# The last stage of a graph kernel: statistics of two steps in one operation, and a table of sums that starts at 1e-8

**Profile.** How to read it: one execution, slowest core, us unless ns; L and a number is a source line. 1 busy time by engine, 2 the same in 40 slices (tenths; PEclk the granted TensorE clock), 3 DMA queues, 4 the chain that set the end, 5 groups by cost and what they waited for, 6 DMA issues and landing times.

```text
span 1881.4 us, 26739 instructions
## 1 busy us (share of the span) xinstructions
PE 1276.0 (68%) x7942; PEld 981.5 (52%) x7942; DVE 1273.5 (68%) x4651; ACT 854.4 (45%) x1851; POOL 1354.5 (72%) x1215
## 2 busy tenths in 40 slices
PE   4776665565555455589989898898989889980000
PEld 3444444343443344367768777777767777760000
DVE  6787864343344344478777787777778787777997
ACT  1121212121121121247566565666656565666998
POOL 7777757777777777777877777787787877843442
PEclk9888877778787777689999999999999999995555
DMA  8999967977777767356666666666666666645674
GB/s 245 290 295 283 288 176 201 237 188 187 174 182 190 184 167 185 98 146 165 145 149 147 145 156 151 151 144 147 150 142 157 152 149 146 145 102 190 239 239 169
DMA packets 323253, 338.49 MB, mean 180 GB/s; under 512 B 159820, under 2 KB 279206, under 8 KB 323110
## 3 DMA queue, kind: packets, MB, share of 16 engines
q1 hardware_dynamic: 257253, 249.61, 44.7%
q0 software_dynamic: 65856, 87.18, 25.0%
HBM read 209.30 MB, written 146.56 MB: 189 GB/s over the span
## 4 chain that ended last, share of the span: by engine, by line
POOL 15%; DVE 12%; DMA 11%; PE 8%; issue 7%; ACT 4%; SPq 1%; DVEq 0%; ACTq 0%; POOLq 0%
POOL arena L514 9%; DMA arena<-node_table 7%; POOL sum_table L587 6%; PE bank L1148 4%; DVE arena L854 4%; DMA arena<-node_table,dst_t 3%; PE bank L1113 2%; DVE arena L929 1%; DVE arena L1004 1%; ACT L681 1%; PE bank L1130 1%; PE bank L1109 1%; DVE arena L987 1%; DVE arena L877 1%; DVE arena L882 1%
## 5 line engine op out<-in xcount | busy, mean ns | idle before, releaser
L514 POOL DMA_INDIRECT arena<-m_table,ptr x392 | 381.5, 973 | 132.3 <-issue 116.4
L587 POOL DMA_INDIRECT sum_table<-arena,put_sum x196 | 316.3, 1614 | 77.4 <-issue 56.7
L514 POOL DMA_INDIRECT arena<-node_table,dst_t x196 | 203.7, 1039 | 65.2 <-issue 58.7
L559 POOL DMA_INDIRECT node_table<-arena x196 | 192.9, 984 | 68.8 <-issue 54.9
L821 DVE TENSOR_TENSOR arena<-bank,arena 96x512 f32<-96x512 f32 x49 | 33.6, 687 | 292.4 <-ACT arena L624 292.4
L514 POOL DMA_INDIRECT kept_x<-x,arena x196 | 187.6, 957 | 59.7 <-issue 59.7
L643 ACT ACTIVATE arena<-bank 96x512 f32<-96x512 f32 (+1 forms) x294 | 151.4, 532 | 156.3 <-PE bank L1113 152.8
L1067 PE MATMUL bank<-ident,arena 128*96 128x128 f32 x392 | 76.4, 357 | 201.5 <-DMA arena<-m_table,ptr 201.5
L1113 PEld LDWEIGHTS bank<-ident,arena 128*96 128x96 f32 x1176 | 152.9, 174 | 110.8 <-issue 62.0
L624 ACT ACTIVATE arena<-bank 96x512 f32<-96x512 f32 x49 | 29.1, 594 | 392.6 <-PE bank L1067 388.0
L1067 PEld LDWEIGHTS bank<-ident,arena 128*96 128x96 f32 x392 | 63.9, 220 | 240.8 <-DMA arena<-m_table,ptr 237.0
(11 more groups left out here) (139 smaller groups left out, 3101.6 us busy)
## 6 DMA issues: line engine op xcount, KB each, us to landing
arena<-node_table SPq DMA_DIRECT2D x98, 576.0 KB, 5.6
node_table<-arena SPq DMA_DIRECT2D x49, 768.0 KB
sum_table<-arena SPq DMA_DIRECT2D x51, 400.0 KB, 6.7
arena<-sum_table SPq DMA_DIRECT2D x48, 400.0 KB, 3.8
arena<-x_columns SPq DMA_DIRECT2D x98, 192.0 KB, 4.2
node_table<-x SPq DMA_DIRECT2D x48, 384.0 KB, 6.1
out<-arena SPq DMA_DIRECT2D x48, 384.0 KB, 2.9
arena<-src_line SPq DMA_DIRECT2D x98, 128.0 KB, 4.5
```

The source lines that it names most:

```text
L514: return pool.indirect_dma_start(out=into, out_offset=None, in_=table, in_offset=bass.IndirectOffsetOnAxis(ap=idx, axis=0)).then_inc(done, 16)
L559: pool.indirect_dma_start(out=node_table, in_=m12[:, b % 3, j, :], in_offset=None, out_offset=bass.IndirectOffsetOnAxis(ap=put_agg[:, t:t ...
L587: pool.indirect_dma_start(out=sum_table, in_=sums[:, b % 3, j, :], in_offset=None, out_offset=bass.IndirectOffsetOnAxis(ap=put_sum[:, t:t ...
```

**Old kernel.**

- time, median of 3 runs: 1876.91 us (1874.40 to 1885.05)
- profiled execution, its own time: 1883.11 us
- profiled execution, span: 1881.4 us
- VectorE, 1780 to 1795 us: start of L987 to start of the next L987: 6.79 us
- same stretch: the 5 small operations L859 to L865, first start to last end: 0.98 us
- same stretch: both additions L1004, first start to last end: 1.82 us
- same stretch: 16 x L854: 2.59 us
- same stretch: L595 on GpSimd: 2.79 us
- DMA busy share from 1725 to 1850 us, in five windows: 0.69 to 0.71
- loads of sums, 400 KB each: issue to landing, median: 3.8 us
- stores of rows, 384 KB each: issue to landing, median: 2.9 us

**Reference program.**

```python
exp_s = jnp.exp(scores)                                            # [edges, 4 heads]
norms = jax.ops.segment_sum(exp_s, rows, num_segments=nvar)[rows]
w = exp_s / (norms + 1e-08)
res = jax.ops.segment_sum(w[:, :, None] * v, rows, num_segments=nvar).reshape(nvar, d)
return embeds + res                                                # _L1_gnn_ref
...
x = _layernorm(x + _L1_gnn_ref(x, ...), axis=-1)                   # eps 1e-5
```

**Change tried.**

- The table of sums is filled with 1e-8 in its four weight columns and 0 elsewhere, from a block of the zeros that GpSimd overwrites at the start. The addition of 1e-8 and its buffer are gone.
- The statistics' small operations (variance, square root, scale, shift) are done for 32 rows at once, for the pairs of steps (1, 2), (3, 4) up to (23, 24); step 0 is alone. The half step, which was the last, is now step 0. ScalarE takes the next pair's square root in the middle of the second step of a pair.
- VectorE makes the next step's addition ahead of the scale and shift. The buffer before normalization has four steps instead of two.
- A store is issued 5 steps behind the load, not 3. The end stores its last step with four transfers, not two.

```diff
-        last_pre = carve(2, ALONG, D)
+        last_pre = carve(4, ALONG, D)
...
+        def last_rows(g):
+            return ALONG if g > 0 else ALONG // 2
+        def last_of(q):
+            return slice(0, 2 * ALONG) if q > 0 else slice(ALONG, ALONG + last_rows(0))
...
-                            zeros[:, None, 0:400].to_broadcast([P, 2, 400])).then_inc(sums_zeroed, 16)
+                            no_sums[:, None, :].to_broadcast([P, 2, 400])).then_inc(sums_zeroed, 16)
...
             # GpSimd
+            pool.wait_ge(zeros_made, 1)
+            nc.gpsimd.memset(no_sums.rearrange("p (r c) -> p r c", c=DV)[:, :, D:DV], NORM_EPS).then_inc(zeros_made, 1)
...
             # SyncE
-            for g in range(LAST + 3 + 1):
+            for g in range(LAST + 5 + 1):
                 if g <= LAST:
                     wait(sp, f_pre_made, g - 1)
...
-                b = g - 3
+                b = g - 5
                 if b >= 0:
                     wait(sp, f_out_made, b + 1)
...
             # ScalarE
+            def last_std_of(q):
+                of = last_of(q)
+                wait(act, f_var_made, q + 1)
+                nc.scalar.activation(last_std[:, q % 2, of], last_var[:, q % 2, of], ACT.Sqrt,
+                                     bias=eps[:, 0:1]).then_inc(f_std_made, 1)
+            last_std_of(0)
             for g in range(LAST + 1):
-                wait(act, f_var_made, g + 1)
-                nc.scalar.activation(last_std[:, u, :], last_var[:, u, :], ACT.Sqrt, ...)
-                wait(act, f_shift_made, g + 1)
+                q, at = (g + 1) // 2, (g + 1) % 2 * ALONG
+                wait(act, f_shift_made, q + 1)
                 wait(act, *turn(f_stored, g - 2, 32))
-                for r in range(ALONG):
-                    made = nc.scalar.activation(last_out[:, u, r, :], last_pre[:, u, r, :], ACT.Identity, ...)
+                for r in range(last_rows(g)):
+                    if r == last_rows(g) // 2 and g % 2 == 0 and g < LAST:
+                        last_std_of(q + 1)
+                    made = nc.scalar.activation(last_out[:, g % 2, r, :], last_pre[:, g % 4, r, :], ACT.Identity, ...)
                 made.then_inc(f_out_made, 1)
...
             # VectorE
             for g in range(LAST + 2):
                 u, b = g % 2, g - 1
+                q, pair_done = (b + 1) // 2, b >= 0 and b % 2 == 0
                 if g <= LAST:
                     wait(dve, *turn(f_in, g, 32))
-                    nc.vector.tensor_scalar(den[:], last_sums[:, u, :, D:DV], NORM_EPS, None, ALU.add).then_inc(f_den_made, 1)
-                    dve.wait_ge(f_den_made, g + 1)
                     wait(dve, f_res_made, g - 1)
-                    nc.vector.reciprocal(inv_den[:, u], den[:].rearrange("p r h -> p (r h)")).then_inc(f_inv_made, 1)
+                    nc.vector.reciprocal(..., last_sums[:, u, 0:n, D:DV]).then_inc(f_inv_made, 1)
                 if b >= 0:
                     dve.wait_ge(f_pre_made, b + 1)
-                    measure(...); variance(b, ...); wait(f_std_made); reciprocal(last_rstd); last_shift
+                    measured = measure(last_pre[:, b % 4], last_moments[:, v], (b + 1) % 2 * ALONG, last_rows(b))
+                if pair_done:
+                    variance(q, ..., last_moments[:, v, of], last_apart[:, of], last_squares[:, of], ...)
                 if g <= LAST:
                     wait(dve, f_res_made, g + 1)
-                    wait(dve, f_out_made, g - 1)
+                    wait(dve, f_out_made, g - 3)
                     # two scalar_tensor_tensor: last_pre = 2 * kept + last_sums
                     made.then_inc(f_pre_made, 1)
+                if pair_done:
+                    wait(dve, f_std_made, q + 1)
+                    wait(dve, f_out_made, 2 * q - 3)
+                    nc.vector.reciprocal(last_rstd[:, v, of], last_std[:, v, of]).then_inc(f_rstd_made, 1)
+                    dve.wait_ge(f_rstd_made, q + 1)
+                    nc.vector.scalar_tensor_tensor(last_shift[:, v, of], ...).then_inc(f_shift_made, 1)
```

More of the change, by code:

```diff
@@ L60, in gnn_program @@
     LAST = UNITS * TG // ALONG
+    PAIRS = LAST // 2 + 1
+    assert LAST % 2 == 0 and UNITS == 4 * LAST + 2
     TAIL = (N - (UNITS - 1) * GE) // TG
@@ L131, in gnn_program @@
         zeros = carve(8 * D)
+        no_sums = zeros[:, 2 * D:2 * D + 400]
         cut = carve(2, GE, dt=BF16)
@@ L192, in gnn_program @@
         last_sums = carve(2, ALONG, DV)
-        last_pre = carve(2, ALONG, D)
+        last_pre = carve(4, ALONG, D)
         last_out = carve(2, ALONG, D)
-        den = carve(ALONG, HEADS)
         inv_den = carve(2, ALONG * HEADS)
[L197 to L204, removed]
+        last_moments = carve(2, 2 * ALONG, 6)
+        last_apart = carve(2 * ALONG)
+        last_squares = carve(2 * ALONG)
+        last_mean2 = carve(2, 2 * ALONG)
+        last_var = carve(2, 2 * ALONG)
+        last_std = carve(2, 2 * ALONG)
+        last_rstd = carve(2, 2 * ALONG)
+        last_shift = carve(2, 2 * ALONG)
+        def last_rows(g):
+            return ALONG if g > 0 else ALONG // 2
+        def last_of(q):
+            return slice(0, 2 * ALONG) if q > 0 else slice(ALONG, ALONG + last_rows(0))
         def group_x(g):
@@ L349, in gnn_program @@
         f_stored = ring("f_stored")
-        f_den_made = sem("f_den_made")
         f_inv_made = sem("f_inv_made")
@@ L401, in _ @@
             sp.dma_start(setup_prev[0:CH, 0:2 * P], prev_chunks).then_inc(lines_loaded, 16)
-            sp.wait_ge(zeros_made, 1)
+            sp.wait_ge(zeros_made, 2)
             for table in (m1_table, m2_table):
@@ L486, in last_views @@
             def last_views(table, s, width):
-                units = min(4, UNITS - 4 * s)
-                v = table[4 * s * GE:(4 * s + units) * GE, :].rearrange("(v w p r) d -> w p v r d", w=2, p=P, r=TG)
-                return [(v[w], units // 2) for w in range(2)]
-            for g in range(LAST + 3 + 1):
+                first, many = (4 * s - 2, 2) if s > 0 else (0, 1)
+                v = table[first * GE:(first + 2 * many) * GE, :].rearrange("(v w p r) d -> w p v r d", w=2, p=P, r=TG)
@@ L493, in _ @@
+                return [(v[w], many) for w in range(2)]
+            for g in range(LAST + 5 + 1):
                 if g <= LAST:
                     wait(sp, f_pre_made, g - 1)
-                    for w, (v, count) in enumerate(last_views(sum_table, g, DV)):
-                        sp.dma_start(last_sums[:, g % 2, w * 8:w * 8 + count * TG, :].rearrange("p (v r) d -> p v r d", r=TG),
+                    for w, (v, many) in enumerate(last_views(sum_table, g, DV)):
+                        sp.dma_start(last_sums[:, g % 2, w * many * TG:(w + 1) * many * TG, :].rearrange("p (v r) d -> p v r d", r=TG),
@@ L497, in _ @@
                                      v).then_inc(f_in[g % 2], 16)
-                b = g - 3
+                b = g - 5
                 if b >= 0:
                     wait(sp, f_out_made, b + 1)
+                    rows = last_out[:, b % 2]
                     if b < LAST:
-                        for w, (v, count) in enumerate(last_views(out, b, D)):
-                            sp.dma_start(v, last_out[:, b % 2, w * 8:w * 8 + 8, :].rearrange("p (v r) d -> p v r d", r=TG)
+                        for w, (v, many) in enumerate(last_views(out, b, D)):
+                            sp.dma_start(v, rows[:, w * many * TG:(w + 1) * many * TG, :].rearrange("p (v r) d -> p v r d", r=TG)
@@ L504, in _ @@
                                          ).then_inc(f_stored[b % 2], 16)
                     else:
-                        sp.dma_start(unit_rows(out, UNITS - 2), last_out[:, b % 2, 0:TG, :]).then_inc(f_stored[b % 2], 16)
+                        for r, n in ((0, UNITS - 4), (2, UNITS - 3), (1, UNITS - 2)):
+                            sp.dma_start(unit_rows(out, n), rows[:, r * TG:(r + 1) * TG, :]).then_inc(f_stored[b % 2], 16)
                         sp.dma_start(out[(UNITS - 1) * GE:N, :].rearrange("(p r) d -> p r d", r=TG),
-                                     last_out[0:TAIL, b % 2, 8:8 + TG, :]).then_inc(f_stored[b % 2], 16)
@@ L509, in _ @@
-            wait_all(sp, f_stored, 32, LAST + 1)
+                                     rows[0:TAIL, 3 * TG:4 * TG, :]).then_inc(f_stored[b % 2], 16)
+            wait(sp, f_stored[0], 32 * (LAST // 2) + 64)
+            wait(sp, f_stored[1], 32 * (LAST // 2))
         @block.gpsimd
@@ L593, in _ @@
                 wait(pool, f_inv_made, g + 1)
-                by_head = last_sums[:, g % 2, :, 0:D].rearrange("p r (h d) -> p r h d", d=DH)
+                n = last_rows(g)
+                by_head = last_sums[:, g % 2, 0:n, 0:D].rearrange("p r (h d) -> p r h d", d=DH)
                 nc.gpsimd.tensor_tensor(
                     by_head, by_head,
-                    inv_den[:, g % 2].rearrange("p (r h) -> p r h", h=HEADS)[:, :, :, None].to_broadcast(
```

(58 more changed lines are left out.)

**After the run.** Faster: a run takes 0.8% less time than it did.

| | before | after |
|---|---|---|
| time, median of 8 runs each | 1880.43 us (1874.40 to 1886.69) | 1868.27 us (1858.07 to 1871.13) |
| ratio | | 0.992, 95% interval 0.990 to 0.994 |
| span of the profiled execution | 1881.4 us | 1866.3 us |
| first load of sums issued at | 1694.92 us | 1697.72 us |
| last stage, from there to the end | 186.5 us | 168.6 us |

The kernel is faster by 0.6 to 1.0% by the interval (11 to 19 us); the medians lie 12.2 us apart. In the profiled executions the last stage became 17.9 us shorter, and it began 2.8 us later. That start scatters: in the eight profiles of this study it lies between 1684.8 and 1697.7 us, and kernels that have the same code ahead of the stage differ by 10.5 us in it.

The account below looks back on a forecast made before the run. ScalarE was taken to bound the changed last stage: about 20.5 us of filling, then twelve pairs of 12.1 us, ending at 166 instead of 179 us. With start and end effects, about 12.5 us saved: 1864.5 us, range 1857 to 1873 us.

Parts of the forecast that it names:

- VectorE sets the pace before the change: Last stage before the change: VectorE has no idle time except 0.4 us a step for ScalarE's root; steps start every 6.78 us.
- the new fill pattern: Start of the kernel, sum table filled with 1e-8 in its weight columns: claimed to move nothing on the path.
- ScalarE waits about 0.6 us a step for the variance and 0.5 us for the shift: Last stage before the change: ScalarE's idle time each step, beside 5.83 us for 16 rows and 0.31 us for the root.
- The bound passes to ScalarE: Last stage after the change: ScalarE bounds at 12.1 us a pair, with VectorE estimated at 11.7 us a pair.
- 12.1 us a pair for ScalarE, 6.07 us a step: Last stage after the change: 32 rows of 0.365 us, a root of 0.31 us and a short wait on ScalarE.
- Row statistics cover GpSimd's multiplication only just, with a wait of 0.4 us in a step without small operations: Last stage, VectorE: 2.59 us of row statistics cover GpSimd's 2.79 us, leaving some 0.4 us of waiting.
- Filling takes 20.5 us before ScalarE's first full step: Start of the last stage: the first pair's shift needs VectorE's steps 0 to 3, about 20.5 us; ScalarE has only 8 rows.
- The first load brings 1 us, the end costs 1.5 us: Ends of the last stage: smaller first load starts it about 1 us earlier; four last stores cost about 1.5 us more than two.
- About half of the small statistics operations, some 0.7 us a step, comes off: Last stage, VectorE, each step: about half of the variance (0.98 us), the scale (0.25 us) and the shift (0.18 us) goes.
- The rival: later stores take over the pace: Last stage: loads or later stores set 6.9 us a step, plus longer filling, 1883 us; no separate chance given.

**Why the prediction was right.**

The forecast was 1864.5 us, 12.5 us less than the 1876.91 us known then; measured were 1868.27 us, 12.2 us less than the 1880.43 us of all eight runs. The mechanism was right. That 12.2 lies so near 12.5 is in part luck: the stage itself gained 17.9 us, 5.4 us more than the sum had. The main cause: the last stage's pace was VectorE's chain, 6.78 us a step, and the change took waits and work out of it until ScalarE's rows bound at 5.84 us a step. That shortened the last stage, from the first load of sums to the end, from 186.5 to 168.6 us.

- *VectorE sets the pace before the change.* Right. With the addition of 1e-8 alone taken out (by a table that starts at 1e-8), the stage fell by 5.3 us, 0.22 us in each of 24 steps, and the step was 6.58 us. The whole time fell by 5.7 us, so the new fill pattern cost nothing that shows, as the prediction had it.
- *ScalarE waits about 0.6 us a step for the variance and 0.5 us for the shift.* The first was misread: of the 17.0 us of idle time ahead of the 25 roots, 14.3 us stand before the first, and in the steady part the wait is about 0.12 us (rows below). The forecast doesn't use the 0.6 us, but they make ScalarE look freer than it was.
- *The bound passes to ScalarE.* Right. After the change ScalarE is busy in 25.00 of 25 us. The margin is thin: 11.67 us a pair against VectorE's 11.51 us (forecast: 11.7 us). With the addition put back, VectorE bound again at 11.98 us a pair and the stage was 4.1 us longer, with 1.1 us of waits for stores in it.
- *12.1 us a pair for ScalarE, 6.07 us a step.* Mis-sized: 11.67 us (and half of 12.1 is 6.05). The sum had a short wait that never came in the steady part, took the root at its full 0.31 us, though between rows it adds only about 0.15 us, and took a row at 0.365 us, from a busy time that holds the tail of each group of 16; 40 rows in one stretch took 14.42 us, 0.360 us each. Over twelve pairs this is 5 us, most of the difference between the 17.9 us that the stage gained and the 12.5 us forecast. By the medians the whole times differ by less than the stages do, 12.2 against 17.9 us. The interval of 11 to 19 us holds both figures, and the start of the stage scatters by 13 us from profile to profile, so a cost outside the stage is neither shown nor excluded.
- *Row statistics cover GpSimd's multiplication only just, with a wait of 0.4 us in a step without small operations.* Right: 0.39 to 0.40 us, once a pair (multiplication 2.79 us, statistics 2.59 us).
- *Filling takes 20.5 us before ScalarE's first full step.* Right: 20.9 us. *The first load brings 1 us, the end costs 1.5 us:* measured 1.5 us and 1.0 us. It took 3.0 us from the load's issue to VectorE's first operation instead of 4.5 us, and 3.9 us from ScalarE's last row to the end instead of 2.9 us.
- *About half of the small statistics operations, some 0.7 us a step, comes off.* On VectorE they went from 2.82 to 1.56 us a pair, 0.63 us a step. The forecast counted this there only, and the total goes by ScalarE; but it makes the pairs look more important than they are. With the statistics made for each step again, and stores issued 4 instead of 5 steps behind the loads, the stage was 169.7 us, 1.1 us more than with pairs, and the whole time was no longer than with pairs (medians of 1863.87 and 1868.27 us, with intervals that overlap). The steps took 6.09 instead of 5.84 us, and the longer filling that pairs need (24.0 instead of 19.1 us before ScalarE's first full step) was gone. Part of what the pairs take off VectorE comes back as the wait for GpSimd.
- *The rival: later stores take over the pace.* It didn't happen in this kernel: no load or store was waited for after the first two steps, with the DMA engines busy 0.80 to 0.83 of the time against 0.69 to 0.71 before. But it lies close by. With statistics for single steps and stores left 5 behind, ScalarE waited 45.9 us for stores and the stage was 213.5 us. With pairs, ScalarE runs far enough behind VectorE that the store is done in time.

ScalarE in the steady part of the kernel before, 16 rows that end at 1790.51 us and the next root:

```profile
1784.68 5.83 ACT L724 ACTIVATE arena<-arena 128x96 f32<-128x96 f32 x16 [0.53 <-DVE arena L997]
1790.63 0.31 ACT L719 ACTIVATE arena<-arena,eps 128x16 f32<-128x16 f32 x1
```

With the new table alone these 0.12 us were gone (0.2 us once are left), and ScalarE's own round of rows, root and 0.53 us of waiting for the shift took 6.56 us, the whole step. By these rows, taking more work off VectorE ahead of the root, with the order left as it was, would have gained nothing more. The change of order was needed for the rest.

What carries the other gain is the order of work across the two engines. Of the 17.9 us, the new table gave 5.3 us, the new order and what came with it 11.5 us, and the pairs 1.1 us. The 11.5 us are the fall from the kernel with the new table alone (stage 181.2 us) to the one with single steps and stores 4 behind (169.7 us), with the addition ahead of scale and shift, the root in the middle of a step, four buffers and the half step first. Two of its parts undone in the kernel after cost 8.5 us (the root at the start of a pair; ScalarE then stands still 0.65 us in each, and 1.1 us are waits for stores) and 10.0 us (scale and shift ahead of the addition; of that, waits for stores have a share). Each is from one run. They overlap, so they don't add up. Four buffers and the half step first were not tried by themselves, nor the new order with the stores left 3 behind, as in the kernel before.

The pace of ScalarE agrees with the Trainium skill: the page "ScalarE: Activation LUTs", section "What ACT_TABLE_LOAD costs", gives 186 ns plus 0.833 ns an element, about 93 ns for each pointer operand, and an overlap of about 93 ns back to back. As an estimate from that page, a row of 96 with pointer scale and bias is 452 ns long and 359 ns apart; here the mean is 452 to 462 ns and the distance 360 ns.

ScalarE is busy without a pause for 140.7 us, and VectorE's 11.51 us a pair leave almost no room to take rows over. So another gain in this stage needs fewer instructions on ScalarE.

**What to carry to other kernels.**

Where two engines hand a small result back and forth (variance, root, scale), put independent work of each between the halves of the hand-over: the addition on one side, half of a step's rows on the other. Here VectorE's wait for the root fell from 10.6 to 2.2 us and ScalarE's wait for the shift from 13.3 to 2.2 us over the stage. Making the small operations wider brought 1.1 us by the profiles and nothing that the whole time shows, since ScalarE's first full step began 4.9 us later. Whoever changes how far one engine runs behind another should re-time the in-order queue that issues loads and stores: with statistics for single steps, one step of distance was worth 43.8 us of the stage (213.5 to 169.7 us).

**What the runs showed of the hardware.**

A small VectorE operation with two inputs in SBUF, begun while a GpSimd multiplication was under way, ended only just after it. The kernel after, in order of time:

```profile
1704.70 2.79 POOL L611 TENSOR_TENSOR arena<-arena 128x1536 f32<-128x1536 f32 x1 [2.05 <-DVE arena L1011]
1705.88 1.63 DVE L883 TENSOR_TENSOR arena<-arena 128x8 f32<-128x8 f32 x1
1707.44 0.16 DVE L884 TENSOR_TENSOR arena<-arena 128x8 f32<-128x8 f32 x1
```

The subtraction of 8 elements took 1.63 us and ended at 1707.51 us, GpSimd's multiplication at 1707.49 us; its neighbour of the same size took 0.16 us. With statistics for single steps and stores 4 behind it took 1.63 us too and ended at 1706.45 us, the multiplication at 1706.42 us. The row statistics, with one input, ran through it at their usual pace (1.31 us for 8). In the steady part the subtraction of 32 takes 0.33 us: at 1776.03 us it begins 0.26 us before the multiplication ends (1776.29 us). The last one, at 1845.03 us with GpSimd idle, takes 0.21 us. By the Trainium skill ("SBUF — State Buffer", section "Who interferes with whom") a VectorE instruction with two SBUF inputs contends with a GpSimd instruction that reads SBUF, and the later one blocks; the trace agrees, with these numbers. In the filling it cost at most 0.5 us, since the additions that followed at 1708.00 us needed GpSimd's result anyway.
